# Two layers of an audio tower on eight cores: squares, scaling, exponentials and stand-in matmuls placed anew

**Profile.** One profiled execution on the slowest core, in us unless ns is written; L12 is line 12 of the kernel. 1 busy time (PEld: TensorE's weight loads), 2 busy tenths in 40 slices (PEclk: granted clock), 3 DMA queues, 4 the chain that ended last, 5 costly groups with the idle time before them and its releaser, 6 DMA issues.

```text
span 656.9 us, 16434 instructions; the slowest of 8 cores (648.2 to 656.9 us)
## 1 busy us (share of the span) xinstructions
PE 533.5 (81%) x4563; PEld 339.1 (52%) x4563; DVE 516.4 (79%) x2506; ACT 433.5 (66%) x1196; POOL 162.6 (25%) x196
## 2 busy tenths in 40 slices
PE   5798889888998988987889997687789685945765
...
DVE  5461323255979999908999999999999999999955
ACT  3367886679785988698779877657845754632331
POOL 7010043330211381142045214105604200211100
PEclk9899886889799999785599999589989655975555
...
DMA packets 1765, 5.23 MB, mean 8 GB/s; under 512 B 162, under 2 KB 1038, under 8 KB 1548
## 3 DMA queue, kind: packets, MB, share of 16 engines
...
...
## 4 chain that ended last, share of the span: by engine, by line
PE 35%; DVE 27%; issue 22%; ACT 12%; POOL 1%; DMA 1%; DVEq 1%; ACTq 0%; SPq 0%; POOLq 0%
DVE w_s L2038 10%; DVE m L2033 7%; PE ps_s L1164 5%; PE ps_s L763 3%; PE ps_vx L1077 3%; PE ps_y L791 2%; PE ps_s L880 2%; PE ps_s L772 2%; DVE m L2021 2%; PE ps_u L1063 2%; ACT pt L1452 1%; ACT squared L1512 1%; PE ps_y L897 1%; PE ps_vx L686 1%; PE ps_u L1065 1%
## 5 line engine op out<-in xcount | busy, mean ns | idle before, releaser
L2038 DVE MATCH_REPLACE8 w_s<-m,w_s 128x188 f32<-128x188 f32 x672 | 219.9, 334 | 0.0
L2033 DVE MAX8 m<-w_s 128x8 f32<-128x188 f32 x576 | 168.3, 338 | 0.7 <-issue 0.5
L1164 PE MATMUL ps_s<-still 128*128 128x256 bf16 x854 | 108.8, 285 | 0.4 <-ACT w_s L1422 0.4
L1164 PEld LDWEIGHTS ps_s<-still 128*128 128x128 bf16 x854 | 86.0, 103 | 17.6 <-issue 4.1
L1614 POOL TENSOR_TENSOR hp<-hrg 128x376 f32<-128x376 f32 (+1 forms) x80 | 65.5, 830 | 113.7 <-ACT hrg L1354 99.6
L1619 POOL TENSOR_TENSOR e_s<-e_s,w_s 128x564 f32<-128x564 f32 x31 | 42.7, 1381 | 131.3 <-ACT w_s L1444 109.4
L880 PE MATMUL ps_s<-hn1T,pack_up 128*128 128x376 f32 (+1 forms) x160 | 63.2, 483 | 5.2 <-ACT hrg L1354 5.1
L1316 ACT ACTIVATE e<-ps_s 128x752 f32<-128x752 f32 x64 | 51.3, 801 | 10.9 <-PE ps_y L795 9.4
L1452 ACT COPY pt<-ps_u 128x380 f32<-128x380 f32 x64 | 30.0, 468 | 42.6 <-PE ps_u L1065 42.3
L1352 ACT ACTIVATE hrg<-ps_s,pack_down 128x376 f32<-128x376 f32 (+1 forms) x80 | 41.3, 517 | 18.9 <-PE ps_s L881 18.3
L1077 PE MATMUL ps_vx<-pt,vp 128*32 128x188 f32 (+2 forms) x384 | 38.7, 357 | 17.2 <-ACT pt L1452 17.1
...
## 6 DMA issues: line engine op xcount, KB each, us to landing
...
hsum<-in_rows SPq DMA_DIRECT2D x1, 2.5 KB
```

Of the source, the lines that this page charges most:

```text
L1164: pe.matmul(bank(b)[:, 0:STAND_IN], still[:, 0:P], still[:], start=True, stop=True)
L2033: dve.max(m8[:, k, t, :], w_s[:, k, t, :]).then_inc(*dve_t.step(f"k{k}r{r}m{t}"))
L2038: dve.match_replace(w_s[:, k, t, :], m8[:, k, t, :], w_s[:, k, t, :], NEG)\
```

**Starting point.**

| | before |
|---|---|
| median of 3 runs (lowest to highest) | 663.12 us (658.19 to 663.19) |
| the profiled execution: time, span of its slowest core | 658.39 us, 656.9 us |
| granted TensorE clock of that core, mean | 0.817 |
| PE, PEld, VectorE busy | 533.5, 339.1, 516.4 us |
| ScalarE, GpSimd busy | 433.5, 162.6 us |
| top-k on VectorE: MATCH_REPLACE8, MAX8 in the rounds, its loads | 219.9, 168.3, 50.4 us |
| scaling on VectorE, a pair: two of 512 columns, one of 256, one of 128 | 0.68, 0.70, 0.42, 0.29 us |
| GpSimd's product of 376 columns (L1614), mean | 0.83 us |
| stand-in matmuls on PE (854) | 108.8 us |

**Computes.**

```python
h = tok(x)                                   # (64, 188, 64)
h = h + attn0(layernorm(h))                  # q, k rms-normed per head of 2; causal softmax
h = h + moe(layernorm(h))                    # top 2 of 16 experts, own layernorm behind
# attn1: q, k layernormed per head of 8
attn = einsum('bhnd,bhmd->bhnm', q, k) * scale
_, top_idx = top_k(attn, k_val)              # k_val = int(188 * 0.3) = 56
attn = softmax(attn + mask, axis=-1)         # mask is 0 at top_idx, -inf elsewhere
h = h + (attn @ v) @ proj_w.T
h = h + ffn1(layernorm(h))                   # the 93 positions with the largest router weight
```

**Patch.**

- The squares of the norms "a" (tokens), "c", "d" and "f" of index 0 and 1 and of the last norm "r" (pair 3) go from ScalarE to VectorE: one scalar_tensor_tensor with a sum for each row of 64.
- The scaling of queries and keys of pairs 2 and 3 (two multiplications of 512 columns, one of 256 and an addition) goes from VectorE to GpSimd; the last step, negc, stays on VectorE as a stage of its own, "ng".
- One exponential of 992 columns and all 128 partitions takes the place of two in each step of the first attention; the memset of the columns that the second one left out goes away.
- A second kind of stand-in, "busy", adds 128 columns of zeros onto ps_y; 530 of them stand in 44 places. The first kind, "idle", goes from 854 to 833, and the places differ: many now stand in the last pair's values.
- All four orders and FILLS are laid anew.

```diff
-DVE_SCALE = newton("b") + ["qr", "qw", "qkp", "self", "negc"]
+SCALED = ["qr", "qw", "qkp", "self"]
+SCALED_BY_POOL = 2
+DVE_SCALE = newton("b")
+POOL_SCALED = ["qr", "qw", "qkp", "self"]
 POOL_FIRST = ["ss"]
 POOL_PARTS = ["rq1", "rk1", "rc1", "rq2", "rk2", "rc2"]
-ACT_ROOT = ["sum", "log", "root", "square"]
+ACT_ROOT = ["log", "root", "square"]
+SUMS_FIRST = {"a": 2, "c": 2, "d": 2, "f": 2, "r": 0}
+SUMS_BY_VECTOR = {"a": (0, 2), "c": (0, 2), "d": (0, 2), "f": (0, 2), "r": (PAIRS - 1, PAIRS)}
 ROOTS = "abcdfgr"
...
-a:1.1 a:1.2 fheads:0 moeT:1 a:1.3 a:1.4 score:0.0 a:1.5 a:1.6 a:1.7 score:0.1 a:1.8 a:1.9 a:1.10 hn2T:1 score:0.2
-idle:1.4 gT:3 idle:1.34 rows:3.7 x:3.0 x:3.1 v0:3 x:3.2 h3T:0 x:3.3 route:0 x:3.4 ffz0:0 x:3.5 x:3.6 x:3.7 x:3.8
-v0:1 rb:2 keys1:0.0 a:1.0 keys1:0.1 moec:1 keys1:0.2 a:1.1 a:1.2 fheads:0 rd:1 a:1.3 a:1.4 score:0.0 a:1.5 rf:1 a:1.6
...
+x:0.13 x:0.14 busy:0.9 rows:1.2 busy:0.1 x:0.15 busy:0.10 gT:1 busy:0.2 x:0.17 x:1.0 x:1.1 rows:1.3 moeT:0 x:1.2 x:1.3
+busy:0.1 score:0.0 a:1.3 a:1.4 score:0.1 a:1.5 a:1.6 hn2T:1 a:1.7 score:0.2 a:1.8 a:1.9 qk1:1 a:1.10 busy:0.2 a:1.11
+x:3.14 x:3.15 busy:0.1 ffT:0 busy:0.21 a:3.0 val:1.0 busy:0.28 val:1.1 x:3.17 a:3.1 moeT:3 a:3.2 a:3.3 busy:0.7 a:3.4
+ffo:2 ffT:2 val:3.0 val:3.1 spread:0 val:3.2 idle:3.104 val:3.3 idle:3.7 val:3.4 idle:3.7 val:3.5 spread:1 val:3.6
...
-FIRST_CONSTANTS = 28
-DVE_CONSTANTS = 43
+FIRST_CONSTANTS = 27
+DVE_CONSTANTS = 42
...
+        dve_q = Steps(sem("vector_scaled"), SCALED)
+        dve_n = Steps(sem("vector_shifts"), ["negc"])
+        pool_q = Steps(sem("pool_scaled"), POOL_SCALED, first=SCALED_BY_POOL)
+
+        act_root = {x: Steps(sem(f"act_roots_{x}"), ACT_ROOT) for x in ROOTS}
+        act_sum = {x: Steps(sem(f"act_sums_{x}"), ["sum"], first=SUMS_FIRST[x]) for x in SUMS_FIRST}
+        dve_sum = {x: Steps(sem(f"vector_sums_{x}"), ["sum"], first=SUMS_BY_VECTOR[x][0]) for x in SUMS_BY_VECTOR}
+
+        def summed_by_vector(tag, n):
+            return n in range(*SUMS_BY_VECTOR[tag])
...
+            def stand_by(_, many):
+
+
+                for _ in range(many):
+                    pe.matmul(ps_y[:, 3 * P:4 * P], still[:, 0:P], still[:, 0:P], start=False, stop=False, skip_group_check=True)
...
                     src = ps_s[n % 2][:, :, 0:2 * UNIT].rearrange("p b (a c) -> p b a c", a=2)
                     dst = e0[:, n % 2].rearrange("p (b a) c -> p b a c", b=2)
-                    act.activation(dst[:, :, :, 0:T], src[:, :, :, 0:T], ACT.Exp)
-                    act.activation(dst[0:S1, :, :, T:UNIT], src[0:S1, :, :, T:UNIT], ACT.Exp).then_inc(*act_f.step(f"ex{n}"))
+                    act.activation(dst, src, ACT.Exp).then_inc(*act_f.step(f"ex{n}"))
...
             def norm_root(tag, n, done, rows):
 
-                steps = act_root[tag]
-                act.wait_ge(*done.of(f"{tag}_cen", n))
-                for m in range(rows.start, rows.stop):
-                    last = act.activation(squared[:, m, :], cen[:, m, :], ACT.Square, accum_out=lnt[:, 1, m:m + 1])
-                last.then_inc(*steps.step("sum"))
-                act.wait_ge(*steps.of("sum", n))
+                if summed_by_vector(tag, n):
+                    act.wait_ge(*dve_sum[tag].of("sum", n))
+                else:
+                    act.wait_ge(*done.of(f"{tag}_cen", n))
+                    for m in range(rows.start, rows.stop):
+                        last = act.activation(squared[:, m, :], cen[:, m, :], ACT.Square, accum_out=lnt[:, 1, m:m + 1])
+                    last.then_inc(*act_sum[tag].step("sum"))
+                    act.wait_ge(*act_sum[tag].of("sum", n))
                 root(lnt[:, 1, rows], lnt[:, 2, rows], lnt[:, 3, rows], tag, n)
...
+            def scaled(i):
+
+                pool.wait_ge(*dve_a.of("b_root", i))
+                q2 = qk0[:].rearrange("p k t (h d) -> p (k t h) d", d=2)
+                pool.tensor_tensor(q2, q2, rr[:].unsqueeze(2).broadcast_to([TP, 256, 2]), ALU.mult).then_inc(*pool_q.step("qr"))
+                pool.wait_ge(*pool_q.of("qr", i))
+                pool.tensor_tensor(qk0[:], qk0[:], rms_w[:].unsqueeze(2).broadcast_to([TP, 2, 2, P]), ALU.mult)\
+                    .then_inc(*pool_q.step("qw"))
+                pool.wait_ge(*pool_q.of("qw", i))
+                qn, kn = (qk0[:, s].rearrange("p t c -> p (t c)") for s in range(2))
+                pool.tensor_tensor(selfp[:], qn, kn, ALU.mult).then_inc(*pool_q.step("qkp"))
+                pool.wait_ge(*pool_q.of("qkp", i))
+                sp2 = selfp[:].rearrange("p (h d) -> p h d", d=2)
+                pool.tensor_tensor(selfs[:], sp2[:, :, 0], sp2[:, :, 1], ALU.add).then_inc(*pool_q.step("self"))
...
-            const(dve.memset(e0[:, :, :, T:UNIT], 0.0))
...
-            def centre(src, tag, i, steps, between=None, rows=slice(0, 4)):
+            def centre(src, spare, tag, i, steps, between=None, rows=slice(0, 4)):
...
+                if summed_by_vector(tag, i):
+                    dve.wait_ge(*steps.of(f"{tag}_cen", i))
+                    for m in range(rows.start, rows.stop):
+                        last = dve.scalar_tensor_tensor(spare[:, m, :], cen[:, m, :], 1.0, cen[:, m, :], ALU.mult, ALU.mult,
+                                                        accum_out=lnt[:, 1, m:m + 1])
+                    last.then_inc(*dve_sum[tag].step("sum"))
+                    fill()
...
+                if i >= SCALED_BY_POOL:
+                    return
...
-                dve.wait_ge(*dve_a.of("self", i))
-                dve.tensor_scalar(negc[:], selfs[:], room[:, 0:1], -1.0, ALU.max, ALU.mult).then_inc(*dve_a.step("negc"))
+                dve.tensor_tensor(selfs[:], sp2[:, :, 0], sp2[:, :, 1], ALU.add).then_inc(*dve_q.step("self"))
+            def shifted0(i):
+
+                dve.wait_ge(*(dve_q if i < SCALED_BY_POOL else pool_q).of("self", i))
+                dve.tensor_scalar(negc[:], selfs[:], room[:, 0:1], -1.0, ALU.max, ALU.mult).then_inc(*dve_n.step("negc"))
```

More of the change, by code:

```diff
@@ L214 @@
 PE_ORDER = """
[L215 to L219, removed]
@@ L225 @@
[L225 to L229, removed]
@@ L235 @@
[L235 to L244, removed]
@@ L245 @@
-val:3.8 val:3.9 val:3.10 val:3.11 val:3.12 val:3.13 spread:1 val:3.14 val:3.15 val:3.16 y1T:3 yn1T:3 proj1:3 spread:2
-h3T:3 route:3 ffz0:3 spread:3 ffz1:3 ffo:3 ffT:3
+tok:0.0 idle:3.8 tok:0.1 idle:3.11 tok:0.2 idle:3.16 tok:0.3 tok:0.4 idle:3.9 tok:0.5 wc:0.0 idle:3.7 wc:0.1 idle:3.26
+tok:0.12 idle:3.6 tok:0.13 idle:3.13 tok:1.0 idle:3.20 tok:1.1 idle:3.22 tok:1.2 v0:0 idle:3.9 tok:1.3 idle:3.13
+rows:0.0 tok:1.4 rows:0.1 rows:0.2 rows:0.3 idle:3.1 a:0.0 a:0.1 tok:1.5 rows:0.4 a:0.2 a:0.3 a:0.4 rows:0.5 a:0.5
@@ new lines @@
+tok:1.12 a:0.6 rows:0.6 a:0.7 tok:1.13 rows:0.7 a:0.8 tok:2.0 a:0.9 a:0.10 y0T:0 tok:2.1 a:0.11 yn0T:0 a:0.12 tok:2.2
+proj0:0 a:0.13 a:0.14 tok:2.3 hn1T:0 a:0.15 gate:0 tok:2.4 a:0.16 gT:0 a:0.17 x:0.0 x:0.1 x:0.2 y0T:1 x:0.3 yn0T:1
+tok:2.5 proj0:1 x:0.4 x:0.5 x:0.6 x:0.7 rows:1.0 x:0.8 hn1T:1 x:0.9 x:0.10 x:0.11 busy:0.16 gate:1 x:0.12 rows:1.1
+x:0.13 x:0.14 busy:0.9 rows:1.2 busy:0.1 x:0.15 busy:0.10 gT:1 busy:0.2 x:0.17 x:1.0 x:1.1 rows:1.3 moeT:0 x:1.2 x:1.3
+rows:1.4 x:1.4 x:1.5 busy:0.1 rows:1.5 busy:0.1 x:1.6 x:1.7 rows:1.6 tok:2.12 busy:0.9 x:1.8 busy:0.3 rows:1.7 hn2T:0
@@ new lines @@
+x:1.9 x:1.10 qk1:0 x:1.11 x:1.12 v0:1 x:1.13 tok:2.13 x:1.14 x:1.15 busy:0.25 a:1.0 a:1.1 x:1.17 moeT:1 fheads:0 a:1.2
+busy:0.1 score:0.0 a:1.3 a:1.4 score:0.1 a:1.5 a:1.6 hn2T:1 a:1.7 score:0.2 a:1.8 a:1.9 qk1:1 a:1.10 busy:0.2 a:1.11
+score:0.3 a:1.12 a:1.13 busy:0.12 a:1.14 a:1.15 fheads:1 busy:0.3 a:1.16 busy:0.5 a:1.17 idle:3.6 score:0.4 idle:3.16
+score:0.5 idle:3.17 score:0.6 idle:3.11 score:0.7 idle:3.8 rows:2.0 y0T:2 rows:2.1 idle:3.1 rows:2.2 idle:3.9 yn0T:2
+rows:2.3 idle:3.1 proj0:2 rows:2.4 idle:3.6 rows:2.5 idle:3.31 hn1T:2 rows:2.6 idle:3.2 gate:2 rows:2.7 idle:3.49 v0:2
@@ new lines @@
+gT:2 val:0.0 idle:3.1 tok:3.0 x:2.0 x:2.1 tok:3.1 x:2.2 x:2.3 tok:3.2 x:2.4 x:2.5 tok:3.3 x:2.6 val:0.1 busy:0.1
+tok:3.4 x:2.7 x:2.8 tok:3.5 x:2.9 x:2.10 x:2.11 x:2.12 x:2.13 busy:0.17 tok:3.12 x:2.14 tok:3.13 x:2.15 busy:0.3 a:2.0
+a:2.1 busy:0.5 x:2.17 v1:0 a:2.2 moeT:2 val:0.2 busy:0.14 val:0.3 a:2.3 a:2.4 val:0.4 a:2.5 val:0.5 a:2.6 val:0.6
+a:2.7 busy:0.7 hn2T:2 a:2.8 qk1:2 a:2.9 val:0.7 a:2.10 a:2.11 val:0.8 a:2.12 a:2.13 a:2.14 val:0.9 busy:0.10 a:2.15
+busy:0.10 val:0.10 busy:0.13 a:2.16 busy:0.5 a:2.17 heads:1 y0T:3 score:1.0 yn0T:3 proj0:3 val:0.11 score:1.1 val:0.12
@@ new lines @@
+rows:3.0 score:1.2 rows:3.1 score:1.3 score:1.4 val:0.13 hn1T:3 val:0.14 gate:3 rows:3.2 val:0.15 rows:3.3 val:0.16
+score:1.5 score:1.6 rows:3.4 y1T:0 rows:3.5 yn1T:0 rows:3.6 score:1.7 gT:3 proj1:0 x:3.0 x:3.1 rows:3.7 v1:1 x:3.2
+h3T:0 v0:3 x:3.3 x:3.4 busy:0.17 x:3.5 route:0 x:3.6 ffz0:0 x:3.7 x:3.8 x:3.9 x:3.10 x:3.11 ffz1:0 x:3.12 x:3.13 ffo:0
+x:3.14 x:3.15 busy:0.1 ffT:0 busy:0.21 a:3.0 val:1.0 busy:0.28 val:1.1 x:3.17 a:3.1 moeT:3 a:3.2 a:3.3 busy:0.7 a:3.4
```

(42 more changed lines are left out.)

93 lines of the change are left out of this document (40 added, 53 removed), and 12 rows, old and new, of the table FILLS.

**Predicted.** Bound by a PE, ScalarE and VectorE chain until the first top-k rounds, then by VectorE until the last pair's route. Exponential 6, squares 4, scaling 1, clock 5, less 2 for stand-ins: 14 us off 663, so 649 us, range 636 to 661.

**Effect.** The edit saved 5.8% of the run time.

| | before | after |
|---|---|---|
| median (lowest to highest), 4 runs each | 661.7 us (658.19 to 663.19) | 622.91 us (621.18 to 623.57) |
| ratio, 95% interval | | 0.9417 [0.937, 0.9464] |
| profiled execution, span of its slowest core | 658.39, 656.9 us | 623.45, 621.9 us |
| granted TensorE clock of that core, mean | 0.817 | 0.863 |
| VectorE, ScalarE, PE busy | 516.4, 433.5, 533.5 us | 519.5, 419.5, 531.4 us |

A forecast was written before the change was run, and what follows sets the result against it.

The forecast's parts named there:

- What bounds the kernel: Until the first top-k rounds, a chain through PE, ScalarE and VectorE; from about 320 us VectorE, until the last pair's route.
- The merged exponential: First attention: one exponential takes 1,010 ns, 145 less than two, 9.3 us over 64 steps; 6 us counted.
- The squares on VectorE: Early norms' 20 squares cost ScalarE 8.8 us, VectorE about half; 3 us gained there, 1 us in the last norm.
- The scaling on GpSimd: Pairs 2 and 3: takes 2.1 us each off VectorE, but GpSimd is slower; net 1 us gained.
- The clock: New orders and stand-ins raise clocks of 0.67 and 0.50 in starved stretches: 3 us in the last 57 us, 2 before.
- the 2 us charged for them: 530 small stand-ins in PE's queue cost 2 us where PE's work is awaited.
- The way to slower that was named: Stand-ins sit before awaited matmuls in PE's queue; GpSimd's scaling delays pair 2's attention 8 us more: 670 us; slower by over 1%: 0.07.

**Why the prediction was wrong.**

The forecast was 649 us, faster; the kernel took 622.91. The direction and what bounds the kernel were right; one term of the sum, the clock that stand-ins bring, was four times too small, another, the orders by themselves, was missing, and the three changes of operations, 11 us in the sum, were worth 7.5.

The main cause of the measured gain is the pair of new orders and stand-in matmuls: with all three changes of operations undone the kernel still took 630.46 us, 31 of the 38.8 us. It has two halves of nearly the same size. The orders alone, with the large stand-ins at their new places (old operations, small stand-ins left out), took 646.96 us against 662.32 before, 15.4 us less. The 530 small stand-ins then brought it to 630.46, 16.5 us less. How the 31 us divide is known to some 5 us only: the interval for the orders alone reaches from 10 to 20 us. With the operations of after, leaving out the small stand-ins cost 13 to 24 us by execution (635.98 to 646.84 us). The second half needs the first: the same stand-ins in the old order made that kernel 4.4 us slower (666.71 us).

1. **What bounds the kernel: right.** Up to the first top-k instruction and once more ahead of pair 2's attention VectorE waits on a chain through PE and ScalarE; from then on it is full. VectorE's idle time fell by 35.7 us over the run (median over the cores, from 130.0 to 94.3), 30.5 of it before pair 2's attention, and its busy time did not fall.
2. **The merged exponential: 6 us forecast, 3.7 measured** (two exponentials put back: 626.58 us). The price was the wrong part. The forecast added up the recorded durations of the two instructions, 801 + 354 ns, set 1,010 ns for the merged one against them, and so counted 145 ns saved a step, 9.3 us in all, of which it took 6. The merged one is recorded with 999 ns, but the two overlap by 104 ns: from the first one's start to the second one's end they took 1,045 ns. The saving is 48 ns a step, 3.1 us in all, and within the scatter of the executions the whole of it reached the end. The Trainium skill, "VectorE: DVE Perf Modes", section on the TRN2 errata, gives ScalarE's instructions a fixed part plus a part by column; this trace agrees, as 240, 752 and 992 columns took 354, 801 and 999 ns.
3. **The squares on VectorE: 4 us forecast, 4.7 measured** (put back on ScalarE: 627.63 us). The size came out, the working did not: it added 251 + 191 ns for a square on ScalarE, but the records overlap and one square follows the other after 239 ns; on VectorE it does after 151.
4. **The scaling on GpSimd: 1 us gained forecast, none seen.** The exponentials and squares account for 8.4 us singly and all three for 7.5. On GpSimd the four steps took 3.6 us a pair (1,158, 1,272, 725 and 398 ns), on VectorE 2.1. It did no harm either: in front of pair 2's attention VectorE idles 1.2 us. The Trainium skill, "GPSIMD Engine Reference", section 3.1, has a tensor_tensor add of 2,048 columns on GpSimd 1.96 times as slow as on VectorE; here, for products of 512 columns, the ratios are 1.7 and 1.8 (1,158 to 684 and 1,272 to 698 ns).
5. **The clock: the step that failed.** The prediction said that the new orders and the stand-ins "should raise the clock of 0.67 and 0.50 in starved stretches", for 5 us, 3 of them in the tail, and charged 2 us for the stand-ins. Measured, the two kinds of stand-in bring about 20 us. The tail's part was right: with the last pair's large stand-ins left out the kernel took 626.76 us, 3.9 us more. The clock of 0.67 is that of a stretch around pair 2's attention; behind that attention the clock stayed low (0.54 to 0.63 by core, before 0.56 to 0.69) and nothing was gained. But the small ones brought another 16.5 us, mainly in two stretches whose clock the prediction did not price. The first runs from VectorE's first step on the second portion's attention to its first top-k instruction; in the kernel before it took 61.1 to 66.8 us at a clock of 0.94 to 0.82, by core. In the new order without the small stand-ins it took 54.3 us on cores that kept 1.00 and 62.4 us on cores at 0.81; with them it took 54.5 to 55.4 us on all eight. The second lies between the first and the second pair's second attention, where they turned 130.7 us at 0.71 into about 121 us at 0.84. Of the 2 us charged for them at most 1 was paid in the new order's first stretch; the old order paid 8 us in the second, where its clock was 0.87 with them and without. The Trainium skill, "TensorE: Matmul & The Clock Gate", Part 1, says that the array's clock is gated by how busy PE has been, at 1.2 GHz by default and after idling and at 2.4 GHz when busy. The traces agree: the granted clock is 0.50 in the tail before and 0.78 with stand-ins ahead of it and in it.
6. **The orders: missing.** The sum held nothing for them apart from the clock. They brought 15.4 us; if the tail's 3.9 us, which come from large stand-ins at new places, are taken off as though the parts added, 11.5 us are the orders' own. In that kernel VectorE starts its top-k at 146.8 us, 7.8 us earlier, and comes to pair 2's attention after 95.4 us of idling in place of 111.2. The wait in front of that attention, 11.0 to 14.7 us by core before, is 1.3 to 2.2 us in it, and is the largest part of what went. About 10 us are lost again in the stretch that fell to a clock of 0.71.

The way to slower that was named (stand-ins stand in front of matmuls that are awaited, and GpSimd's scaling delays pair 2's attention, 670 us) did not come. Its first half shows in the old order: with the stand-ins put there VectorE idled 10 us in place of 2.6 between the first and the second pair's second attention, and its wait for a product of PE there grew from 0.6 to 4.1 us. It does not show in the order laid for them.

What stays open: which of the moved steps, or which part of the new fill counts, gives the orders' 15.4 us, and which of the 44 places of the small stand-ins matter. The scaling was not tried alone. Why some cores keep their clock in a stretch and others lose it, with the same instructions, is not shown.
